# A one-core transformer layer (attention plus experts): the softmax denominators move behind the first quarter of the value products, with three smaller moves

## The chip, the cores and the metric

The kernel runs on one core of a Trainium2 chip. The metric is the device time of one execution in microseconds (us), as a median of runs. The engines are called TensorE (PE; PEld is its weight load), VectorE (DVE), ScalarE (ACT), GpSimd (POOL) and SyncE (SP, which here only issues DMAs). Each works through its own list of instructions in order and waits on semaphores for the others.

## The reference, cut to what matters

The input x is 4 batches of 512 tokens of 128 numbers. Everything is float32.

```python
xn = layernorm(x)
# attention, 16 heads of 64
q, k, v = xn @ Wq, xn @ Wk, xn @ Wv
probs = softmax(einsum('bind,bjnd->bijn', q, k) / 8, over j)
attn = einsum('bijn,bjnd->bind', probs, v) @ Wo
a = gamma * normalised(xn + attn) + beta
# 8 experts, the two best of a token, weighted
p = softmax(xn @ router_w.T); p = p on its two largest, over their sum
y = sum over experts e of p[e] * ((silu(xn @ gate[e] + gb[e]) * (xn @ up[e] + ub[e])) @ down[e] + db[e])
out = x + a + y
```

## The kernel before, in words

Attention is cut into 32 units: 4 batches (B) times 8 head pairs (NP); `u // NP` is the batch. Softmax needs three things in a unit: the maximum of each query's scores (one pass of products, `scores_for_max`, and `maximum` on DVE), the scores again with the maximum taken off (`scores`, `scores_shift`) and exponentiated by ACT in four blocks of keys, `kt` = 0 to 3 (`exponent`, L733), and the sum of the exponentials. float32 accuracy is had from matmuls on rounded parts: q, k, x and the weights are held as a `hi` and a `lo` half.

The four engines' loops are staggered, and all are written out by hand in `unit(u)` of each engine. Unit u of PE holds: scores and shift of u in four blocks, with the maximum's products of u+1 behind each block; q and k of u+2 (`project`); one slice of v; the output projection of u-2 (`output_share`, L441); the transpose of the maxima of u+1 (`turn_max`, L394); the denominators of u-1 (`denominators`, L426 or L432); and the value products of u-1 in four quarters (`values`, L416, two heads side by side).

The denominators' way is this. POOL adds the four blocks of exponentials (`first_sums` L1192, `other_sums` L1200 and L1204). ACT and DVE split these sums into two float16 parts (`round_sums` L720, `lower_sums` L923); units 0 to 3, 29 and 31 (`WHOLE`) skip this. PE sums over the partitions into bank 7 of PSUM (L432). ACT then takes a logarithm and exp(-x) of it (`guess_inverse`, L726 and L728), and DVE does a Newton step (`invert` L912, `invert_more` L917). DVE's queue goes on with `lower_sums` of u, the rest of its unit, and at the head of its next unit with `normalise` (L932), which makes `o_norm` out of the value products in bank 6 and the inverse.

Banks 6 and 7 are also where `scores_for_max(u+1, 1)` writes. So in PE's unit u the second block of the maximum's products (L388, `kt` = 1) waits for `o_ready` of u-2, that is for `normalise(u-2)` at the head of DVE's unit u. In what follows this is called the bank wait.

Other work rides along. Units 3 to 11 of POOL prepare the experts' weights (`take_last_row` L1228, `split` L1233), and in units 5 to 11 POOL waits for `sums_split`, DVE's L923, before that. Units 9 to 16 of POOL work out the routing (`extra`), units 17 to 28 scatter rows. DVE works out the variances for the attention's last layernorm (`base_variances`: twice two `bn_stats`, L1007, then four `bn_aggr`, L1013, and L1016), before each unit's end. At the head of unit 30 (`HOST`) all engines run the experts. At the end, DVE and POOL add the experts' outputs `y_in` to `rest` (`sum_y` L1051 on DVE, L1489 on POOL), and the last unit's output is projected and normalised.

At the very start PE repeats a meaningless matmul (`keep_warm`, L624), 12 times ahead of the first four transposes and three times behind them.

Of the kernel before, what the change touches and what calls it, by code (L numbers as in the profile page):

```python
# [30 lines left out]
FILL = 3  # L31
# [4 lines left out]
def layer_kernel(nc: bass.Bass, x, wq, wk, wv, wo, gamma, beta, router_w,  # L36
# [5 lines left out]
    with ExitStack() as ctx:  # L42
# [147 lines left out]
        xt_lo_ready = sem("xt_lo_ready")  # L190
        rows_turned = sem("rows_turned")
# [136 lines left out]
        def _(pe):  # L328
# [21 lines left out]
            def route_logits(b, bank):  # L350
                pe.wait_ge(xt_lo_ready, b + 1)
                for t in range(TB * b, TB * b + TB):
                    at, tok = 2 * E * (t % TB), slice(P * t, P * t + P)
                    both = rw_parts[:, :, :].rearrange("p a e -> p (a e)")
                    pe.matmul(psum[:, bank, at:at + 2 * E], xt_hi[:, tok], both, start=True, stop=False)
                    mm = pe.matmul(psum[:, bank, at:at + E], xt_lo[:, tok], rw_parts[:, 0, :], start=False, stop=True)
                mm.then_inc(logits_ready, 1)

            def project(u):
                b, pair = u // NP, u % NP  # L360
                tok, cols = slice(S * b, S * b + S), slice(P * pair, P * pair + P)
                if pair == 0:
                    pe.wait_ge(*((xt_lo_ready, b + 1) if u else (xt_hi_ready, 1)))
                if u == 0:
                    pe.wait_ge(w_hi_begun, 1)
                if u == 2:
                    pe.wait_ge(w_split_all, 1)
                for which, bank in ((1, k_bank), (0, q_bank)):
                    if u == 1 and which == 0:
                        scores_for_max(0, 0)  # L370
                    o = psum[:, bank + 2 if u == 1 else bank, :]
                    pe.matmul(o, wqk_hi[:, which, cols], xt_hi[:, tok], start=True, stop=False)  # L372
                    if u == 0 and which:
                        pe.wait_ge(w_split, 1)
                    pe.matmul(o, wqk_lo[:, which, cols], xt_hi[:, tok], start=False, stop=False)  # L375
                    if u == 0 and which:
                        pe.wait_ge(xt_lo_ready, 1)
                    pe.matmul(o, wqk_hi[:, which, cols], xt_lo[:, tok], start=False, stop=True).then_inc(qk_ready, 1)  # L378
# [79 lines left out]
            def unit(u):  # L458
                more = u + 1 < UNITS
                for kt in range(TB):  # L460
# [24 lines left out]
                    if more:  # L485
                        if kt == 0:
                            if u == 0:
                                pe.wait_ge(v_kept, len(FIRST))
                            if 3 <= u <= 5:
                                pe.wait_ge(xt_lo_ready, u - 1)  # L490
# [24 lines left out]
                if u >= 1:  # L515
# [14 lines left out]
                if u >= 1:  # L530
                    for kt in range(TB):
# [3 lines left out]
                        values(u - 1, kt)  # L535

# [91 lines left out]
            turn(0, turn_bank)  # L628
            keep_warm(FILL)
            project(0)  # L630
# [27 lines left out]
        def _(act):  # L658
# [38 lines left out]

            def copy_xt(b, bank):
                act.wait_ge(xt_turned, b + 1)
# [36 lines left out]
            def unit(u):  # L736
# [15 lines left out]
                if u in (13, 21, 29):  # L752
                    base_inverse_root((u - 13) // 8)
# [63 lines left out]
            copy_xt(0, turn_bank)  # L817
# [13 lines left out]
        def _(dve):  # L831
# [36 lines left out]

            def lower_xt(b, bank):
                dve.wait_ge(xt_hi_ready, b + 1)  # L870
# [63 lines left out]
            def unit(u):  # L934
# [27 lines left out]
                if u == HOST:  # L962

                    sum_y(B - 1)
                    sum_y(B - 2)
# [6 lines left out]
                if u >= 10 and (u - 10) % 8 < 3 and u < HOST:  # L972
                    base_variances((u - 10) // 8, (u - 10) % 8)
# [194 lines left out]
            lower_xt(0, turn_bank)  # L1168
# [10 lines left out]
            normalise(LAST - 1)  # L1179
            invert(LAST)  # L1180
# [430 lines left out]
```

## Time and profile before

| | before |
|---|---|
| median of 3 runs | 500.13 us (500.01 to 501.0) |
| the profiled execution | 499.9 us, span 498.2 us |
| PE busy | 479.8 us, 96% |
| PE weight load busy | 311.8 us, 63% |
| DVE busy | 405.0 us, 81% |
| ACT busy | 310.1 us, 62% |
| POOL busy | 383.4 us, 77% |
| DMA | 21.74 MB, mean 44 GB/s |

The profile is of one execution. The span is from its first to its last instruction, 1.7 us less than that execution's own time. The shares are means over stages that differ: start (to about 18 us), attention units (to about 390), experts (to about 459), and the last two units. Rows of a timeline give start, duration, engine, line, what is written and read, and in brackets how long the engine sat idle before and what released it.

### The profile page before, as it was taken

Reading aid. Unit: us, or ns where it says so; the run is one execution under the profiler, and the core shown is the slowest. Engines: PE = TensorE matmul, PEld = TensorE weight load, DVE = VectorE, ACT = ScalarE, POOL = GpSimd, SP = SyncE. Lnnn points to the kernel's source line nnn. Section 1 sums busy time; section 2 is a strip of 40 time slices with the busy share of each in tenths; the row PEclk is TensorE's granted clock in tenths of the full one; section 3 lists DMA queues with packets and bytes.
Section 4 is the critical chain, followed back from the end, with each engine's and each line's share of the span. In section 5 each row is a group of like instructions: output and inputs, shape, how many; then the busy total and the mean of one; then the engine's idle time right before and its main releaser. Section 6 shows DMA issues by size and latency. Waiting matters only on the chain.

```text
span 498.2 us, 8489 instructions
## 1 busy us (share of the span) xinstructions
PE 479.8 (96%) x2999; PEld 311.8 (63%) x2999; DVE 405.0 (81%) x656; ACT 310.1 (62%) x481; POOL 383.4 (77%) x331
## 2 busy tenths in 40 slices
PE   8999999999999999999999999999999998999974
PEld 5666656666665666666566666666665687887432
DVE  4878998888898998889988888888889765655765
ACT  4767667766776666666666676666667544445531
POOL 5997787777898785989988788788789654655782
PEclk9999999999999999999999999999999999999989
DMA  8940111111000003000000000000001222220601
GB/s 266 229 61 3 43 43 43 42 43 42 2 1 1 4 1 84 2 2 0 12 16 18 12 16 18 12 16 18 11 17 40 70 78 60 75 64 23 169 23 64
DMA packets 27662, 21.74 MB, mean 44 GB/s; under 512 B 3089, under 2 KB 25175, under 8 KB 27620
## 3 DMA queue, kind: packets, MB, share of 16 engines
q1 hardware_dynamic: 25348, 16.95, 14.0%
q0 software_dynamic: 2272, 4.24, 2.6%
q8 instruction: 25, 0.41, 0.4%
q14 instruction: 17, 0.14, 0.1%
HBM read 13.19 MB, written 8.40 MB: 43 GB/s over the span
## 4 chain that ended last, share of the span: by engine, by line
PE 69%; POOL 17%; DVE 4%; issue 4%; ACT 4%; another core or an unknown queue 0%; POOLq 0%; DVEq 0%; ACTq 0%
PE psum L416 14%; PE psum L401 13%; PE psum L388 5%; POOL psums L1204 4%; PE psum L407 4%; POOL psums L1192 4%; POOL psums L1200 4%; PE psum L441 3%; PE psum L594 3%; PE psum L372 3%; PE psum L571 2%; PE psum L378 2%; PE psum L375 2%; PE psum L580 2%; PE psum L432 2%
## 5 line engine op out<-in xcount | busy, mean ns | idle before, releaser
L733 ACT ACTIVATE probs<-psum 128x1024 f32<-128x1024 f32 x128 | 130.9, 1026 | 67.3 <-PE psum L407 59.1
L899 DVE TENSOR_REDUCE q_top<-psum 128x2 f32<-128x1024 f32 x128 | 151.3, 1222 | 9.9 <-PE psum L388 8.0
L416 PE MATMUL psum<-probs,v_now 128*64 128x512 f32 x512 | 116.9, 598 | 0.0
L1192 POOL TENSOR_TENSOR psums<-probs 128x1024 f32<-128x1024 f32 x32 | 76.7, 2396 | 32.8 <-ACT probs L733 31.8
L1204 POOL TENSOR_TENSOR psums<-psums 128x512 f32<-128x512 f32 x64 | 81.9, 1300 | 2.5
L1200 POOL TENSOR_TENSOR psums<-probs 128x1024 f32<-128x1024 f32 x32 | 76.6, 2393 | 2.0 <-ACT probs L733 1.7
L416 PEld LDWEIGHTS psum<-probs,v_now 128*64 128x64 f32 x512 | 35.6, 138 | 61.5 <-issue 57.7
L1355 POOL DMA_INDIRECT ys<-stage,home x39 | 38.2, 979 | 32.0 <-DVE stage L1137 21.1
L401 PE MATMUL psum<-q_hi,k_hi 64*128 64x512 f32 x256 | 56.3, 433 | 1.1 <-ACT probs L733 1.1
L388 PE MATMUL psum<-k_hi,q_hi 64*128 64x512 f32 x256 | 52.4, 400 | 0.8 <-DVE o_norm L932 0.7
L407 PE MATMUL psum<-shift,ones_r 64*128 64x512 f32 x256 | 51.3, 392 | 0.0
L401 PE MATMUL psum<-q_lo,k_hi 64*128 64x512 f32 x256 | 51.3, 392 | 0.0
L401 PE MATMUL psum<-q_hi,k_lo 64*128 64x512 f32 x256 | 51.1, 391 | 0.0
L401 PEld LDWEIGHTS psum<-q_hi,k_hi 64*128 64x128 f32 x256 | 24.1, 184 | 36.0 <-issue 24.1
L1348 POOL DMA_INDIRECT xs_sorted<-xn,pos x32 | 35.3, 1102 | 8.3 <-issue 6.6
L912 DVE TENSOR_TENSOR inverse<-psum,inverse 128x512 f32<-128x512 f32 x32 | 22.1, 692 | 22.6 <-ACT inverse L728 22.6
L726 ACT ACTIVATE inverse<-psum 128x512 f32<-128x512 f32 x32 | 19.1, 596 | 34.1 <-PE psum L432 26.8
L720 ACT ACTIVATE sums<-psums 128x512 f16<-128x512 f32 x52 | 32.4, 623 | 9.9 <-POOL psums L1204 9.9
L923 DVE SCALAR_TENSOR_TENSOR sums<-psums,sums 128x512 f16<-128x512 f32 x52 | 36.7, 744 | 0.2
L441 PEld LDWEIGHTS psum<-wo_sb,o_norm 128*128 128x128 f32 x240 | 31.4, 192 | 5.6 <-issue 2.9
L1128 DVE TENSOR_TENSOR sums<-psum,gated 128x256 f32<-128x256 f32 x39 | 16.5, 423 | 22.3 <-PE psum L580 10.0
L441 PE MATMUL psum<-wo_sb,o_norm 128*128 128x128 f32 x240 | 32.0, 276 | 2.6 <-DVE o_norm L932 2.5
(214 smaller groups left out, 925.8 us busy)
## 6 DMA issues: line engine op xcount, KB each, us to landing
xs_sorted<-sums SPq DMA_DIRECT2D x10, 260.0 KB, 8.5
xs_in<-xs_sorted SPq DMA_DIRECT2D x10, 260.0 KB
y_in<-ys SPq DMA_DIRECT2D x8, 256.0 KB, 4.7
rest<-in_L_attn_h_dram SPq DMA_DIRECT2D x4, 256.0 KB, 4.7
stage<-in_L_ffn_gate_w_dram SPq DMA_DIRECT2D x8, 128.0 KB, 2.1
acc<-in_L_ffn_gate_w_dram SPq DMA_DIRECT2D x8, 128.0 KB, 3.0
stage<-in_L_ffn_up_w_dram SPq DMA_DIRECT2D x8, 128.0 KB, 3.1
acc<-in_L_ffn_up_w_dram SPq DMA_DIRECT2D x8, 128.0 KB, 3.8
```

The costliest lines, as they stand in the source:

```text
L388: mm = pe.matmul(psum[:, mx_bank(qt) + h, :], q_hi[of, par, P * qt:P * qt + P], k_hi[of, par, :], start=True, stop=True)
L401: pe.matmul(psum[:, sc_bank + 2 * (kt % 2) + h, :], of_k[of, par, keys], of_q[of, par, :], start=(n == 0), stop=False)
L407: mm = pe.matmul(psum[:, sc_bank + 2 * (kt % 2) + h, :], ones_r[of, :], shift[of, u % 2, :], start=False, stop=True)
L416: mm = pe.matmul(o[DH * h:DH * h + DH, :], v_now[:, kt, at:at + DH], probs[:, par, kt, h, :], start=(kt == 0), stop=(kt == TB - 1))
L441: mm = pe.matmul(psum[:, bank, P * t:P * t + P], o_norm[:, P * t:P * t + P], wo_sb[:, u % NP, :], start=True, stop=True)
L733: act.activation(probs[:, u % 2, kt, :, :], psum[:, bank:bank + 2, :], ACT.Exp, scale=SCALE)\
L899: dve.tensor_reduce(tops[:, :, qt], psum[:, mx_bank(qt):mx_bank(qt) + 2, :], AX.X, ALU.max)\
L923: dve.scalar_tensor_tensor(out=sums_16[:, 1, h, :], in0=psums[:, u % 2, h, :], scalar=UP, in1=sums_16[:, 0, h, :], op0=ALU.mult, op1=ALU.s ...
L1192: pool.tensor_tensor(psums[:, par, :, :], probs[:, par, 0, :, :], probs[:, par, 1, :, :], ALU.add)\
L1200: pool.tensor_tensor(psums[:, 2, :, :], probs[:, par, 2, :, :], probs[:, par, 3, :, :], ALU.add)\
L1204: pool.tensor_tensor(psums[:, par, h, :], psums[:, par, h, :], psums[:, 2, h, :], ALU.add)\
L1355: pool.indirect_dma_start(out=ys[:, :], out_offset=bass.IndirectOffsetOnAxis(ap=home[:, i:i + 1], axis=0), in_=y_out[:, i % 4, :], in_offs ...
```

## The change

Four things move.

1. In units 9 to 28 PE's `denominators(u-1)` no longer stands ahead of the value products but behind their first quarter.
2. The first batch is transposed, rounded and projected in two halves of 256 tokens (`turn_first`, `copy_first`, `lower_first`, `project_first`), and one warm matmul in place of three stands behind the transposes.
3. DVE's variances of batch 0 move from units 10 to 12 to units 15 to 17; ACT's logarithm and exponential for them move from unit 13 to 18. Those of batches 1 and 2 stay where they were (18 to 20, 26 to 28, and on ACT 21 and 29).
4. `sum_y(B - 2)` (two additions of 128x512) leaves DVE's unit 30 and stands behind `normalise(LAST - 1)`, ahead of `invert(LAST)`.

```diff
-FILL = 3
+FILL = 1
...
+            def turn_first(half):
+
+                for k in range(2 * half, 2 * half + 2):
+                    pe.wait_ge(xn_ready, k + 1)
+                    mm = pe.transpose(psum[:, turn_bank - half, P * k:P * k + P], xn[:, k, 0:D], ident[:, :])
+                mm.then_inc(half_turned, 1)
+
+            def project_first():
+
+                pe.wait_ge(w_hi_begun, 1)
+                of = ((1, k_bank), (0, q_bank))
+                for half in range(2):
+                    tok = slice(256 * half, 256 * half + 256)
+                    pe.wait_ge(half_ready, half + 1)
+                    for which, bank in of:
+                        pe.matmul(psum[:, bank, tok], wqk_hi[:, which, 0:P], xt_hi[:, tok], start=True, stop=False)
+                    pe.wait_ge(w_split, 1)
+                    for which, bank in of:
+                        pe.matmul(psum[:, bank, tok], wqk_lo[:, which, 0:P], xt_hi[:, tok], start=False, stop=False)
+                    pe.wait_ge(half_lowered, half + 1)
+                    for which, bank in of:
+                        mm = pe.matmul(psum[:, bank, tok], wqk_hi[:, which, 0:P], xt_lo[:, tok], start=False, stop=True)
+                        if half:
+                            mm.then_inc(qk_ready, 1)
...
-                if u >= 1:
+                if u >= 1 and not 9 <= u < HOST - 1:
                     if last(u):
                         pe.wait_ge(o_ready, u - 1)
                     denominators(u - 1)
...
                         values(u - 1, kt)
+                        if kt == 0 and 9 <= u < HOST - 1:
+
+                            denominators(u - 1)
...
             keep_warm(WARM)
-            turn(0, turn_bank)
+            turn_first(0)
+            turn_first(1)
             keep_warm(FILL)
-            project(0)
+            project_first()
             project(1)
...
+            def copy_first(half):
+                tok = slice(256 * half, 256 * half + 256)
+                act.wait_ge(half_turned, half + 1)
+                act.activation(xt_hi[:, tok], psum[:, turn_bank - half, tok], ACT.Copy).then_inc(half_ready, 1)
...
-                if u in (13, 21, 29):
-                    base_inverse_root((u - 13) // 8)
+                if u in (18, 21, 29):
+                    base_inverse_root((18, 21, 29).index(u))
...
+            def lower_first(half):
+                tok = slice(256 * half, 256 * half + 256)
+                dve.wait_ge(half_ready, half + 1)
+                mm = dve.tensor_tensor(xt_lo[:, tok], psum[:, turn_bank - half, tok], xt_hi[:, tok].bitcast(F32), ALU.subtract)
+                mm.then_inc(half_lowered, 1)
...
                 if u == HOST:

                     sum_y(B - 1)
-                    sum_y(B - 2)
...
-                if u >= 10 and (u - 10) % 8 < 3 and u < HOST:
-                    base_variances((u - 10) // 8, (u - 10) % 8)
+                for b, first in enumerate((15, 18, 26)):
+                    if first <= u < first + 3:
+                        base_variances(b, u - first)
...
             normalise(LAST - 1)
+            sum_y(B - 2)
             invert(LAST)
```

TensorE's list in a unit of the middle, before: behind the output projection and the transpose of the maxima come the denominators (four float16 matmuls) and then the eight value products.

```order
488 L441 MATMUL psum<-wo_sb,o_norm 128x128 x4
489 L394 MATMUL psum<-ident,q_top 128x128
490 L432 MATMUL psum<-sums,parts 64x512 x4
491 L416 MATMUL psum<-probs,v_now 64x512 x8
492 L401 MATMUL psum<-q_hi,k_hi 128x512 x2
```

The same place in the changed kernel, whose line numbers differ:

```order
491 L463 MATMUL psum<-wo_sb,o_norm 128x128 x4
492 L416 MATMUL psum<-ident,q_top 128x128
493 L438 MATMUL psum<-probs,v_now 64x512 x2
494 L454 MATMUL psum<-sums,parts 64x512 x4
495 L438 MATMUL psum<-probs,v_now 64x512 x6
496 L423 MATMUL psum<-q_hi,k_hi 128x512 x2
```

The four float16 matmuls moved behind the first two of the eight value products; nothing else in the unit moved.

VectorE's list at the end of the program, before, from the last split of sums to the last inverse:

```order
449 L923 SCALAR_TENSOR_TENSOR sums<-psums,sums 128x512 x2
450 L1051 TENSOR_TENSOR rest<-rest,y_in 128x512 x4
451 L932 TENSOR_TENSOR o_norm<-psum,inverse 128x512
452 L996 TENSOR_TENSOR xn<-xn,psum 128x4x128
453 L912 TENSOR_TENSOR inverse<-psum,inverse 128x512
454 L917 SCALAR_TENSOR_TENSOR inverse<-inverse 128x512
455 L932 TENSOR_TENSOR o_norm<-psum,inverse 128x512
456 L912 TENSOR_TENSOR inverse<-psum,inverse 128x512
457 L917 SCALAR_TENSOR_TENSOR inverse<-inverse 128x512
```

And in the changed kernel:

```order
449 L961 SCALAR_TENSOR_TENSOR sums<-psums,sums 128x512 x2
450 L1089 TENSOR_TENSOR rest<-rest,y_in 128x512 x2
451 L970 TENSOR_TENSOR o_norm<-psum,inverse 128x512
452 L1034 TENSOR_TENSOR xn<-xn,psum 128x4x128
453 L950 TENSOR_TENSOR inverse<-psum,inverse 128x512
454 L955 SCALAR_TENSOR_TENSOR inverse<-inverse 128x512
455 L970 TENSOR_TENSOR o_norm<-psum,inverse 128x512
456 L1089 TENSOR_TENSOR rest<-rest,y_in 128x512 x2
457 L950 TENSOR_TENSOR inverse<-psum,inverse 128x512
458 L955 SCALAR_TENSOR_TENSOR inverse<-inverse 128x512
```

Two of the four additions to `rest` moved five instructions down, between the last but one `normalise` and the last unit's inverse.

## Rows read from the trace of the kernel before

**Rows 1.** The page's part 4: the chain that ended last, by engine.

```profile
PE 69%; POOL 17%; DVE 4%; issue 4%; ACT 4%; another core or an unknown queue 0%; POOLq 0%; DVEq 0%; ACTq 0%
```

**Rows 2.** Timeline of units 23 and 24, all engines: start, us, engine, line.

```profile
312.05 0.62 PE L432 MATMUL psum<-sums,parts 128*64 128x512 f16 x4
312.51 3.60 PE L416 MATMUL psum<-probs,v_now 128*64 128x512 f32 x16
312.72 0.60 ACT L726 ACTIVATE inverse<-psum 128x512 f32<-128x512 f32 x1 [0.96 <-PE psum L432]
...
315.38 1.28 DVE L923 SCALAR_TENSOR_TENSOR sums<-psums,sums 128x512 f16<-128x512 f32 x2
316.58 0.68 DVE L932 TENSOR_TENSOR o_norm<-psum,inverse 128x512 f32<-128x512 f32 x1
...
318.23 0.40 PE L388 MATMUL psum<-k_hi,q_hi 64*128 64x512 f32 x2
```

**Rows 3.** Timeline, units 19 and 29: o_norm and the bank wait's matmul.

```profile
255.72 0.67 DVE L932 TENSOR_TENSOR o_norm<-psum,inverse 128x512 f32<-128x512 f32 x1
...
257.28 0.40 PE L388 MATMUL psum<-k_hi,q_hi 64*128 64x512 f32 x2
...
378.03 0.69 DVE L932 TENSOR_TENSOR o_norm<-psum,inverse 128x512 f32<-128x512 f32 x1
...
379.20 0.40 PE L388 MATMUL psum<-k_hi,q_hi 64*128 64x512 f32 x2
```

**Rows 4.** Timeline, unit 12: the variances ahead of o_norm.

```profile
168.99 0.47 DVE L1007 BATCH_NORM_STATS2 stats<-acc 128x6 f32<-128x128 f32 x2
...
169.57 0.67 DVE L932 TENSOR_TENSOR o_norm<-psum,inverse 128x512 f32<-128x512 f32 x1
...
170.30 0.50 PE L388 MATMUL psum<-k_hi,q_hi 64*128 64x512 f32 x2
```

**Rows 5.** Timeline, unit 15: o_norm and the bank wait's matmul.

```profile
206.75 0.68 DVE L932 TENSOR_TENSOR o_norm<-psum,inverse 128x512 f32<-128x512 f32 x1
...
207.86 0.40 PE L388 MATMUL psum<-k_hi,q_hi 64*128 64x512 f32 x2
```

**Rows 6.** Timeline, units 16 to 18: the same two, and a Newton step between.

```profile
218.58 0.68 DVE L932 TENSOR_TENSOR o_norm<-psum,inverse 128x512 f32<-128x512 f32 x1
...
220.06 0.42 PE L388 MATMUL psum<-k_hi,q_hi 64*128 64x512 f32 x2
...
228.76 1.25 DVE L917 SCALAR_TENSOR_TENSOR inverse<-inverse 128x512 f32<-128x512 f32 x1
...
231.50 0.68 DVE L932 TENSOR_TENSOR o_norm<-psum,inverse 128x512 f32<-128x512 f32 x1
...
232.26 0.47 PE L388 MATMUL psum<-k_hi,q_hi 64*128 64x512 f32 x2
...
244.81 0.50 PE L388 MATMUL psum<-k_hi,q_hi 64*128 64x512 f32 x2 [0.20 <-DVE o_norm L932]
```

**Rows 7.** Timeline, units 9 and 10: POOL behind DVE's split sums.

```profile
142.33 1.64 DVE L923 SCALAR_TENSOR_TENSOR sums<-psums,sums 128x512 f16<-128x512 f32 x2
...
144.05 1.30 POOL L1233 TENSOR_TENSOR w_lo<-w_lo,w_hi 128x512 fp32r<-128x512 f32 x1 [0.63 <-DVE sums L923]
```

**Rows 8.** Timeline of the last two units.

```profile
474.52 2.75 DVE L1051 TENSOR_TENSOR rest<-rest,y_in 128x512 f32<-128x512 f32 x1
...
478.02 1.38 PE L441 MATMUL psum<-wo_sb,o_norm 128*128 128x128 f32 x8 [2.47 <-DVE o_norm L932]
...
479.55 2.50 POOL L1204 TENSOR_TENSOR psums<-psums 128x512 f32<-128x512 f32 x2
...
487.83 0.69 DVE L912 TENSOR_TENSOR inverse<-psum,inverse 128x512 f32<-128x512 f32 x1 [2.31 <-ACT inverse L728]
```

**Rows 9.** Busy time by stretch: length, engines, PE's granted clock, DMA share.

```profile
479.40:481.00 1.60, 1.60 (x6) 0.57 (x8) 0.69 (x1) 0.56 (x1) 1.52 (x3) 0.50 0.04 10
```

**Rows 10.** Timeline of the start, ACT: the first k rounded.

```profile
9.98 0.60 ACT L710 ACTIVATE k_hi<-psum 128x512 fp32r<-128x512 f32 x1 [0.80 <-PE psum L378]
```

More of the change, by code:

```diff
@@ L190, in layer_kernel @@
         xt_lo_ready = sem("xt_lo_ready")
+        half_turned = sem("half_turned")
+        half_ready = sem("half_ready")
+        half_lowered = sem("half_lowered")
         rows_turned = sem("rows_turned")
@@ L350, in route_logits @@
             def route_logits(b, bank):
-                pe.wait_ge(xt_lo_ready, b + 1)
+                pe.wait_ge(*((xt_lo_ready, b) if b else (half_lowered, 2)))
                 for t in range(TB * b, TB * b + TB):
@@ L362, in project @@
                 if pair == 0:
-                    pe.wait_ge(*((xt_lo_ready, b + 1) if u else (xt_hi_ready, 1)))
-                if u == 0:
-                    pe.wait_ge(w_hi_begun, 1)
+                    pe.wait_ge(xt_lo_ready, b)
                 if u == 2:
@@ L372, in project @@
                     pe.matmul(o, wqk_hi[:, which, cols], xt_hi[:, tok], start=True, stop=False)
-                    if u == 0 and which:
-                        pe.wait_ge(w_split, 1)
                     pe.matmul(o, wqk_lo[:, which, cols], xt_hi[:, tok], start=False, stop=False)
-                    if u == 0 and which:
-                        pe.wait_ge(xt_lo_ready, 1)
                     pe.matmul(o, wqk_hi[:, which, cols], xt_lo[:, tok], start=False, stop=True).then_inc(qk_ready, 1)
@@ L489, in unit @@
                             if 3 <= u <= 5:
-                                pe.wait_ge(xt_lo_ready, u - 1)
+                                pe.wait_ge(xt_lo_ready, u - 2)
                             if u == 2 or 6 <= u <= 8:
@@ L816, in _ @@
             round_wv(0)
-            copy_xt(0, turn_bank)
+            copy_first(0)
+            copy_first(1)
             round_wv(1)
@@ L867, in norm @@
                                              op0=ALU.subtract, op1=ALU.mult).then_inc(xn_ready, 1)
+            def lower_first(half):
[3 more added lines that the diff above has]
+                mm.then_inc(half_lowered, 1)
             def lower_xt(b, bank):
-                dve.wait_ge(xt_hi_ready, b + 1)
+                dve.wait_ge(xt_hi_ready, b)
                 dve.tensor_tensor(xt_lo[:, S * b:S * b + S], psum[:, bank, :],
@@ L1167, in _ @@
                .then_inc(w_split, 1)
-            lower_xt(0, turn_bank)
+            lower_first(0)
+            lower_first(1)
             lower(0, 1)
```

2 lines of the change are left out of this document (1 added, 1 removed).

## The prediction, made before the changed kernel was run

> **What bounds the kernel now.** I read the page's chain of waits first: 69% of it is TensorE and 17% POOL [rows 1]. So most attention units are as long as TensorE's list, and a shorter stretch waits for POOL. Of DVE's chain one must then ask how much slack it has, and that is read from the timeline, unit by unit, at one place: the bank wait, the L388 of the second block, which may not start before `o_norm` of two units earlier is finished.
>
> Take units 23 and 24. The denominators start at 312.05 and are done at 312.67; ACT's logarithm starts at 312.72; then come the exponential, `invert`, the Newton step, the two splits of sums, which end at 316.66, and `o_norm`, which ends at 317.26. The L388 starts at 318.23 [rows 2]. The gap is 0.97 us. In unit 12 the wait did bind: `o_norm` ended at 170.24 and L388 started at 170.30 [rows 4], so 0.06 of a gap is only the semaphore. The slack of an ordinary unit is 0.91. ACT's idle time ahead of its logarithm, 0.96 with the denominators as releaser [rows 2], says that this chain starts when the denominators end and not when ACT gets free.
>
> **Part 1, the denominators.** Nothing is added or removed. The 16 recorded passes of the eight value products take 3.60 from first start to last end [rows 2], so a quarter of them takes 0.86 to 0.90; I take 0.86. The denominators and everything behind them (logarithm, exponential, `invert`, the Newton step, both splits, a unit's variances, `o_norm`) come 0.86 later against TensorE. TensorE itself does the same work, and L388 waits if 0.86 is more than the slack. Ordinary units (14 and 22 to 26) have 0.91, so they lose nothing, by 0.05. Wherever DVE has more in its queue ahead of `o_norm`, TensorE stalls. Behind the stalled L388 stand all the rest of the unit's products, so a stall is paid in full; only the first L401 of the third block, which otherwise waits about 0.1 for ACT, gives back what restarting costs.
>
> - Units 19 to 21 and 27 to 29 come behind the variances that do not move. Their gaps run from 0.89 in the first to 0.48 in the last [rows 3] and are 3.66 together, less 6 x 0.06 is 3.30 of slack. Only 0.83 of it is in unit 19. Against 6 x 0.86 = 5.16 they stall 1.86 in sum.
> - Unit 15 has a gap of 0.43 (207.43 to 207.86) [rows 5], slack 0.37: it stalls 0.49.
>
> The splits are also what POOL waits for in units 5 to 11. In unit 10 POOL started L1233 at 144.05, behind a wait of 0.63 for the L923 pair that started at 142.33 and ended at 143.97 [rows 7]. There POOL is the chain, and its lateness goes on to the routing step for which DVE waits ahead of the next `o_norm`. Delayed by 0.86, less a little of the 0.36 by which that pair was longer than the usual 1.28 [rows 2, 7]: 0.77.
>
> **Part 3, the variances, in the same count.** They leave units 10 to 12. Two `bn_stats` take 0.47 [rows 4], of which 0.08 overlaps the next instruction, so each of the first two steps is worth 0.39; for the third (four `bn_aggr` and a `tensor_scalar`) I take 0.52, an estimate from the 0.46 to 0.57 by which the gaps of rows 3's kind shrink below the ordinary 0.97. Unit 11 waits for POOL, so it gets nothing. Unit 12 was waiting and is now 0.86 - 0.39 = 0.47 later. Unit 13 was waiting too: 0.86 - 0.52 = 0.34.
>
> They arrive in units 15 to 17, and so ahead of `o_norm` in units 16 to 18. Unit 16: gap 219.26 to 220.06 = 0.80 [rows 6], slack 0.74, load 0.86 + 0.39 = 1.25, stall 0.51. Unit 17: 232.18 to 232.26, slack 0.02 [rows 6]; there the Newton step took 1.25 where 0.69 is usual, since POOL was reading at the same time [rows 6]. I let 0.35 of that fall away with the new position: stall 1.25 - 0.02 - 0.35 = 0.88. Unit 18 waited for POOL's sums, with L388 at 244.81 after a wait of 0.20 [rows 6]; TensorE alone would have been there about 244.45. Now TensorE arrives 0.51 + 0.88 late and then has 0.91 of slack against 0.86 + 0.52, stall 0.47 with rounding: 244.45 + 1.39 + 0.47 + 0.06 = 246.37, which is 1.56 later than 244.81. Had the first two stalls been hidden by POOL altogether, only 0.5 would be left; that is the lower bound.
>
> ACT's two small instructions in unit 18 go into its 0.96 of idle time [rows 2], which the delay makes longer: nothing.
>
> Sum of parts 1 and 3: 1.86 + 0.49 + 0.77 + 0.47 + 0.34 + 1.56 = 5.49. Bounds: the denominators' 0.62 holds about 0.12 above two full passes; if that goes, the delay is 0.74 and some twelve stalls shrink by 0.12 each, and with unit 16 to 18 at their lower bound the sum is 3. If switching to float16 and back in the middle of the value products costs 0.1, the delay is 0.96, all ten or so stalls grow by 0.1 and seven ordinary units pass their slack by 0.05: 7.
>
> **Part 4, the end.** DVE's four additions L1051 take 0.69 each, but the fourth took 2.75, from 474.52 to 477.27 [rows 8]: POOL was reading its sums, and DVE had to wait until that instruction was over. `o_norm` of unit 29 followed, and TensorE stood idle 2.47 until 478.02 [rows 8]. With the pair for batch 2 gone `o_norm` is ready at 474.6, and TensorE goes on when ACT's third exponential is there, at about 475.7: 2.3 earlier. It also would not have slowed down: after the idle time the granted clock was 0.50, the lower level (1.2 GHz), between 479.40 and 481.00 [rows 9]; the eight passes of L441 took 1.38 [rows 8] where elsewhere they take 1.05.
>
> That is more than can be kept. POOL's last sums (two of 1.25 from 479.55, [rows 8]) hold up the last denominators, and the moved pair now stands ahead of the last `invert`, together with a Newton step, while POOL alternates with them. Put in order: Newton step of unit 30 asked for at 479.2, served 480.3 to 481.0; POOL's second sum 481.0 to 482.3; first L1051 482.3 to 482.9; POOL's first L1489 to 484.2; second L1051 to 484.9; last `invert` at 484.95 instead of 487.83 [rows 8]; then its Newton step waits once more, 0.55. Gain 2.88 - 0.55 = 2.3. Bounds: 4.0 without any such collision (denominators right behind POOL's sums), nothing if DVE is served last each time.
>
> The Trainium skill, "SBUF — State Buffer", section "Who interferes with whom", says that a DVE instruction with two SBUF inputs and a GpSimd instruction that reads SBUF exclude each other for the whole instruction. By that rule, the 2.75 is one such lock and my order of turns is right; the trace agrees with its 2.75 against 0.69. Were the port shared in proportion instead, the gain would be nearer 3.3.
>
> **Part 2, the start.** The halves let rounding and transposing overlap; `xt_lo` is complete about 0.4 earlier. But k and q now finish together, after twelve shorter products, at about 9.9, and ACT rounds k first, at 9.98 before [rows 10]. The chain goes through k, then q, then DVE's first maxima. Gain 0.1; bounds 0.4, and a loss of 0.3 if a matmul of 256 columns does not hide its weight load. One warm matmul less fills no gap that is longer than before.
>
> **The sum.** The profiled execution took 499.9. 499.9 + 5.5 - 2.3 - 0.1 = 503.0; the median of the runs is 0.2 above that execution, so 503.2; I say 503.1.
>
> **The rivals.**
>
> *The end outweighs the stalls (faster).* DVE's longer instructions of units 9 to 17 were long because POOL read beside them; 0.86 later many find POOL through. If nearly all of that falls away and the delay is 0.74, parts 1 and 3 cost 2.8; with the full 4.0 at the end and 0.4 at the start: 499.9 + 2.8 - 4.4 = 498.3, median 498.5. For it: the 1.25 in unit 17 [rows 6]. Against: in units 19 to 29 the Newton step has its usual length, and their 1.86 stands. It decides from where the stalls are less than the gain behind unit 30.
>
> *Ordinary units stall too.* Their margin is 0.05. A delay of 1.06 (float16 matmuls between quarters, as in the upper bound and 0.1 more) makes 7 x 0.15 and adds 0.2 to eleven stalls: 503.2 + 3.3 = 506.5. Nothing in the trace shows such a switch in the middle of units; behind the transpose it costs at most 0.1.
>
> *The end gives nothing.* The moved pair falls on POOL's sums and additions, and the last `invert` is no earlier: 503.2 + 2.3 = 505.5. Against it: before, that DVE stood idle 2.31 ahead of the last `invert` [rows 8], about what the pair needs.
>
> *The stalls stay small and cancel.* The delay finds 0.2 more slack than I read and POOL hides units 16 to 18: 3.0 - 2.4, about 500.7: no measurable change.
>
> **How the numbers follow.** A difference of 0.2%, 1.0 us, is about what a measurement of this kernel can tell from none. Forecast (501.2 to 505) 0.57; ordinary units too 0.10; end gives nothing 0.08; cancel 0.11; end outweighs 0.14. So slower 0.75, same 0.11, faster 0.14. The range for 8 in 10 leaves out half of the faster case and the far end of the slow ones: 499.2 to 506.2. The forecast's own range is 501.2 to 505.
>
> **What would show it.** Right: in units 19 to 21, 27 to 29 and 12 to 18 L388 has idle time released by `o_norm`, 0.3 to 0.9 each, and in units 22 to 26 almost none; the logarithm starts 0.86 later behind the transpose of the maxima; in unit 10 POOL waits about 1.4 for the splits; behind unit 30 TensorE's idle 2.47 is gone and its clock stays at the upper level. Wrong: if L388 shows no waits in units 19 to 29, part 1's delay is less than I took; if the end gains 4, the order of turns with POOL is wrong; if from unit 15 to unit 18 the kernel loses under 0.5, POOL hid the middle.

## The result, and the profile after

The changed kernel took 508.95 us, the median of ten runs, against 499.45 for the kernel before. Two of the ten runs were thrown far out, to 780 and 945 us, and are left out of the ratio; the median of the other eight is 508.4. The ratio is 1.0176, with a 95% interval of 1.0152 to 1.0201, so the loss is clear of noise. The profiled execution took 508.9 with a span of 507.2. The forecast was 503.1 with a range of 499.2 to 506.2: the direction was right, the loss is three times as large, and the time lies outside the range.

The page of the changed kernel, part 4 (share of the chain that ended last) and, from part 5, the group of the bank wait's matmul (line 388 is now line 410: busy us, mean ns, idle time ahead of it and its releaser):

```profile
PE 76%; DVE 11%; ACT 5%; issue 4%; POOL 4%; DVEq 0%; POOLq 0%; ACTq 0%
...
L410 PE MATMUL psum<-k_hi,q_hi 64*128 64x512 f32 x256 | 53.5, 412 | 9.0 <-DVE o_norm L970 7.8
```

Against [rows 1] DVE has gone from 4% to 11% of the chain. The bank wait's matmul now has 9.0 us of idle time, 7.8 of it behind `o_norm`. So TensorE does stall there, and where it does is a question for the timeline:

```profile
208.03 0.51 PE L410 MATMUL psum<-k_hi,q_hi 64*128 64x512 f32 x2 [0.49 <-DVE o_norm L970]
...
233.48 0.50 PE L410 MATMUL psum<-k_hi,q_hi 64*128 64x512 f32 x2 [0.48 <-DVE o_norm L970]
...
246.13 0.51 PE L410 MATMUL psum<-k_hi,q_hi 64*128 64x512 f32 x2 [0.26 <-DVE o_norm L970]
...
283.87 0.50 PE L410 MATMUL psum<-k_hi,q_hi 64*128 64x512 f32 x2 [0.27 <-DVE o_norm L970]
...
387.96 0.80 PE L410 MATMUL psum<-k_hi,q_hi 64*128 64x512 f32 x2 [5.50 <-DVE o_norm L970]
```

The first four are stalls of the kind forecast, in units 15, 17, 18 and 21. The last, in unit 29, is not: 5.50 us. DVE and POOL just ahead of it (timeline: start, us, engine, line; DVE's variances are those of batch 2, `small` takes the variance plus epsilon):

```profile
380.26 1.29 DVE L961 SCALAR_TENSOR_TENSOR sums<-psums,sums 128x512 f16<-128x512 f32 x2
381.46 0.37 DVE L1051 BATCH_NORM_AGGREGATE mv<-stats 128x2 f32<-128x6 f32 x4
381.87 5.44 DVE L1054 TENSOR_SCALAR small<-mv 128x4 f32<-128x4 f32 x1
387.22 0.68 DVE L970 TENSOR_TENSOR o_norm<-psum,inverse 128x512 f32<-128x512 f32 x1
...
381.49 0.97 POOL L1388 DMA_INDIRECT xs_sorted<-xn,pos  x1 [0.30 <-issue]
382.49 2.50 POOL L1423 TENSOR_TENSOR rest<-rest,gb 128x512 f32<-128x512 f32 x2
384.93 2.35 POOL L1232 TENSOR_TENSOR psums<-probs 128x1024 f32<-128x1024 f32 x1
393.60 2.38 POOL L1240 TENSOR_TENSOR psums<-probs 128x1024 f32<-128x1024 f32 x1 [6.32 <-ACT probs L764]
```

A `tensor_scalar` of four columns, DVE's smallest instruction in this unit, took 5.44 us. It ended at 387.31, when POOL's row of three instructions without a gap ended (384.93 + 2.35 = 387.28). The third of them, `first_sums`, has a semaphore wait for ACT's first two blocks in front, and these were done at 383.52 (ACT's timeline below): a wait that was already met did not break the row.

```profile
381.42 2.10 ACT L764 ACTIVATE probs<-psum 128x1024 f32<-128x1024 f32 x2 [1.49 <-issue]
```

The same place in the kernel before:

```profile
377.92 0.17 DVE L1016 TENSOR_SCALAR small<-mv 128x4 f32<-128x4 f32 x1
...
378.84 0.97 POOL L1348 DMA_INDIRECT xs_sorted<-xn,pos  x1 [0.30 <-issue]
379.84 2.53 POOL L1383 TENSOR_TENSOR rest<-rest,gb 128x512 f32<-128x512 f32 x2
382.33 2.36 POOL L1192 TENSOR_TENSOR psums<-probs 128x1024 f32<-128x1024 f32 x1
```

There it took 0.17, 1.9 us ahead of POOL's first addition. In the changed kernel it is asked for only 0.6 ahead of it: DVE's chain in this unit is some 4 us later than before, and POOL's scatters only 2.6.

TensorE's clock is lower behind the idle time. Busy time by stretch in the changed kernel (stretch, its length, busy time and instructions of PE, PEld, DVE, ACT, POOL, then PE's granted clock, DMA share, GB/s):

```profile
381.80:387.90 6.10, 0.66 (x6) 0.19 (x2) 6.07 (x4) 1.68 (x2) 5.45 (x4) 0.79 0.06 18
387.90:390.00 2.10, 2.04 (x10) 1.67 (x12) 2.10 (x3) 0.00 (x0) 0.00 (x0) 0.50 0.00 0
390.00:392.00 2.00, 2.00 (x14) 1.53 (x12) 1.24 (x2) 1.02 (x1) 0.00 (x0) 0.50 0.00 0
392.00:396.00 4.00, 4.00 (x27) 2.82 (x25) 3.12 (x5) 2.65 (x6) 2.38 (x1) 0.98 0.14 26
```

After the idle 5.5 the granted clock is 0.50, the lower level (1.2 GHz), until about 392; the passes are listed with 0.63 a pair where 0.40 is usual.

The table splits the difference of the two spans, 9.0 us, by stretch of the program. Up to unit 29 it goes by the start of the bank wait's matmul, unit by unit:

| stretch | changed less before, us | forecast |
|---|---|---|
| start, to unit 8 | -0.9 | -0.1 |
| units 9 to 28 | +3.9 | +5.05 |
| unit 29, to its first projection matmul | +7.6 | +0.44 |
| the experts' stage | +1.7 | 0 |
| the end | -3.4 | -2.3 |

Unit 29's 7.6 is 5.3 of the long `tensor_scalar` beyond its usual 0.17, 0.4 of the ordinary stall, and 1.9 of the lower clock (387.96 to 392.61 is 4.65; the same stretch took 2.75 before). The experts' 1.7 can't be told from chance. The code of that stage is the same in all kernels here. From its first to its last gate product (`w_hi` by `xst_hi`) it took 64.2 in the profiled execution of before, 66.3 in the changed kernel, and 67.0 in late_eps and in p2_only below, whose times are those of the kernel before.

So the theory that went into the experiments was this: the change costs some 5 us for being late, and part 1 pushes one small DVE instruction into POOL's row, which costs 5 to 7 more. The rivals: the long instruction waits for something else (the scatter on POOL's queue, `bn_aggr`'s results), or the loss is spread and would come in another form without it.

### The profile page after: what moved, and what is told of

It is laid out like the page before. It is cut to its first block, busy times and chain, and to the rows that moved or that the text cites. A ratio compares the mean times of both kernels' runs of the same rounds, so it can differ in the third digit from the quotient of the medians.

```text
span 507.2 us, 8499 instructions
## 1 busy us (share of the span) xinstructions
PE 481.0 (95%) x3003; PEld 311.0 (61%) x3003; DVE 403.5 (80%) x657; ACT 307.9 (61%) x482; POOL 380.7 (75%) x331
## 4 chain that ended last, share of the span: by engine, by line
PE 76%; DVE 11%; ACT 5%; issue 4%; POOL 4%; DVEq 0%; POOLq 0%; ACTq 0%
PE psum L438 14%; PE psum L423 14%; PE psum L410 6%; PE psum L463 5%; PE psum L429 4%; PE psum L398 4%; PE psum L605 3%; DVE sums L961 3%; PE psum L399 3%; PE psum L400 3%; PE psum L619 3%; PE psum L454 2%; PE psum L596 2%; DVE inverse L950 2%; DVE inverse L955 2%
## 5 line engine op out<-in xcount | busy, mean ns | idle before, releaser
L937 DVE TENSOR_REDUCE q_top<-psum 128x2 f32<-128x1024 f32 x128 | 149.5, 1217 | 8.0 <-PE psum L410 7.4
L438 PE MATMUL psum<-probs,v_now 128*64 128x512 f32 x512 | 120.3, 598 | 0.0
L438 PEld LDWEIGHTS psum<-probs,v_now 128*64 128x64 f32 x512 | 34.2, 136 | 52.0 <-issue 47.7
L410 PE MATMUL psum<-k_hi,q_hi 64*128 64x512 f32 x256 | 53.5, 412 | 9.0 <-DVE o_norm L970 7.8
L410 PEld LDWEIGHTS psum<-k_hi,q_hi 64*128 64x128 f32 x256 | 24.4, 186 | 24.7 <-DVE o_norm L970 14.7
L1388 POOL DMA_INDIRECT xs_sorted<-xn,pos x32 | 32.6, 1019 | 8.3 <-issue 6.7
L961 DVE SCALAR_TENSOR_TENSOR sums<-psums,sums 128x512 f16<-128x512 f32 x52 | 35.4, 721 | 0.0
L817 ACT ACTIVATE gated<-psum 128x256 f32<-128x256 f32 x39 | 15.0, 385 | 28.4 <-PE psum L598 24.0
```

Of the source, the lines that this page charges most:

```text
L410: mm = pe.matmul(psum[:, mx_bank(qt) + h, :], q_hi[of, par, P * qt:P * qt + P], k_hi[of, par, :], start=True, stop=True)
L438: mm = pe.matmul(o[DH * h:DH * h + DH, :], v_now[:, kt, at:at + DH], probs[:, par, kt, h, :], start=(kt == 0), stop=(kt == TB - 1))
L937: dve.tensor_reduce(tops[:, :, qt], psum[:, mx_bank(qt):mx_bank(qt) + 2, :], AX.X, ALU.max)\
L961: dve.scalar_tensor_tensor(out=sums_16[:, 1, h, :], in0=psums[:, u % 2, h, :], scalar=UP, in1=sums_16[:, 0, h, :], op0=ALU.mult, op1=ALU.s ...
```

## The experiments

A delta below is the end of `o_norm` in a unit, less that of the kernel before in its profiled execution; deltas follow lateness through the program. The kernel before had medians of 499.5 to 502.0 beside the different runs, so times are compared by their ratio to it and not directly. The numbers in brackets behind a ratio are its 95% interval.

**eps_reduce.** Batch 2's variances are copied by a reduction over one element; its epsilon is left out.

```diff
+                if b == 2:
+                    dve.tensor_reduce(small[:, 4, g], mv[:, g, 1].unsqueeze(2), AX.X, ALU.add).then_inc(base_var, 1)
+                    return
                 dve.tensor_scalar(small[:, 4, g], mv[:, g, 1], EPS, None, ALU.add).then_inc(base_var, 1)
```

> The changed kernel, but in unit 28 the addition of epsilon to batch 2's variances (a tensor_scalar on 128x4, 5.44 us long in the profile of after) is a tensor_reduce over one element; epsilon is left out there. Theory L (the tensor_scalar needs what it shares with POOL and gets it only when POOL's row of instructions ends): the reduce takes 0.2, o_norm of unit 27 is ready about 5.2 earlier, TensorE has no idle 5.5 in unit 29 and no slow clock behind it; 7.6 less than after, so about 1.5 above before: ratio to before 1.003, median about 501. Rival W (the instruction waits for its inputs or for memory traffic): the reduce waits just as long, ratio stays at 1.018.

Measured: 503.68, ratio 1.0033 (1.0009 to 1.0058), span 501.8. Timeline of this kernel, DVE and POOL at the same place:

```profile
381.93 0.16 DVE L1055 TENSOR_REDUCE small<-mv 128x4 f32<-128x4 f32 x1
...
381.55 0.97 POOL L1391 DMA_INDIRECT xs_sorted<-xn,pos  x1 [0.30 <-issue]
382.55 2.54 POOL L1426 TENSOR_TENSOR rest<-rest,gb 128x512 f32<-128x512 f32 x2
```

Asked at the same distance from POOL's addition, 0.62 ahead, the reduction takes 0.16. The delta in unit 29 is 4.0 instead of 9.2. Of the loss of 1.76% 0.33% is left: most of it hung on the form of one instruction of 128x4. The rest is the forecast's own mechanism, less what the end gives.

**beta_later.** The same from POOL's side: in unit 29 its two additions come behind its sums, so that an ACT wait stands between the scatter and the next work.

```diff
-                if u == HOST - 1:
-                    pool.wait_ge(sums_split, 2 * splits(u))
-                    add_beta(0, 2)
                 first_sums(u)
                 other_sums(u)
+                if u == HOST - 1:
+                    pool.wait_ge(sums_split, 2 * splits(u))
+                    add_beta(0, 2)
```

> The changed kernel, but POOL's two additions of beta in unit 29 stand behind its sums of that unit instead of ahead of them, so that POOL has no unbroken row of work beside the end of DVE's unit 28. Theory L: the tensor_scalar waits at most for one scatter or for nothing (under 1.5 us), 6 to 7.6 less than after, of which up to 2.6 comes back if POOL's later additions hold up the experts: 501 to 503.5. Rival W: no change of the 5.44, about 509 or more.

Measured: 503.04, ratio 1.0021 (0.9987 to 1.0056). Timeline of this kernel, DVE and POOL:

```profile
382.08 0.17 DVE L1054 TENSOR_SCALAR small<-mv 128x4 f32<-128x4 f32 x1
...
381.70 0.97 POOL L1388 DMA_INDIRECT xs_sorted<-xn,pos  x1 [0.31 <-issue]
383.82 2.40 POOL L1232 TENSOR_TENSOR psums<-probs 128x1024 f32<-128x1024 f32 x1 [1.15 <-ACT probs L764]
```

The `tensor_scalar` has its 0.17 back while POOL's indirect DMA is being issued beside it. So neither the scatter nor `bn_aggr` is what it waited for; the row that begins with the additions is.

**p1_only.** The kernel before with part 1 alone.

```diff
-                if u >= 1:
+                if u >= 1 and not 9 <= u < HOST - 1:
...
                         values(u - 1, kt)
+                        if kt == 0 and 9 <= u < HOST - 1:
+                            denominators(u - 1)
```

> The kernel before with part 1 alone. Theory (delay of 0.86 against slack, plus the lock in unit 28): start as before, units 10 to 28 about 4 to 5 longer (with stalls in units 11 to 13 and 19 to 21, 27 to 29), 7.6 in unit 29, end as before: 511 to 513, ratio 1.025. If the lock comes only with the other parts' times: 504.

Measured: 510.73, ratio 1.0197 (1.0136 to 1.0257), span 507.8. Deltas: -0.7 in unit 9, +1.2 in unit 13, +2.2 in 14, +1.5 in 18, +3.8 in 28, +9.4 in 29. Part 1 alone makes the whole loss, with the same long instruction (DVE's timeline of this kernel):

```profile
382.06 5.43 DVE L1018 TENSOR_SCALAR small<-mv 128x4 f32<-128x4 f32 x1
```

**no_p1.** The changed kernel without part 1: the two edits of p1_only taken back.

> The changed kernel with the denominators back in front of the value products; start, variances and end as changed. By the prediction's sum and the traces (start -0.9, end -3.4, variances between -0.5 and +1.5): 498.2 + 0 - 4.3 + 0.5 of span, ratio 0.992, about 495.5. If part 1 is not what costs, it stays above 505.

Measured: 497.67, ratio 0.9923 (0.989 to 0.9956), span 495.9: faster than the kernel before. Deltas: -0.8 in unit 11, -1.5 in 13, -0.8 in 16, -0.9 in 18. Part 3 gains 0.7 by leaving units 10 to 12 and gives almost as much back in units 15 to 17: it nets 0.1.

**no_p1_p3 and p2_only.** Parts 2 and 4, and part 2 alone (in the first, part 3 is taken back too; in the second, part 4 as well).

> Parts 2 and 4 alone. Part 3 gained 0.75 in units 12 and 13 and lost 0.7 by unit 17 in no_p1, so leaving it out changes 0.1: ratio 0.992, span 495.5 to 496.5. If part 3 did carry a gain: 497.

> Part 2 alone, the start in halves. The prediction said 0.1, bounds -0.3 to 0.4; the traces after it: unit 8 is 0.78 to 0.87 earlier in the runs with it, but 0.69 earlier in the run that has part 1 alone, so its own share should be 0.1 to 0.2 and the rest the start of a run: span 497.3 to 498.1, ratio within 0.998 to 1.002. If it is worth the whole 0.8: from the first bn_stats to unit 0's first score 0.8 less than before (14.7), not 0.2.

Measured: 500.24, ratio 0.9967 (0.9938 to 0.9996), and 501.75, ratio 1.0011 (0.998 to 1.0042). For the first I had expected 0.992, the ratio of no_p1. Their intervals overlap, and up to unit 28 the two traces differ by 0.2 (deltas -0.8 and -1.0), so the rest of that difference stays unexplained.

The whole time does not tell part 2 from nothing; the trace of the start does, a little. From the first transpose to the first score of unit 0 it is 10.72 on average in ten traces with part 2 (10.54 to 10.89) and 10.98 in four without (10.86 to 11.07): part 2 is worth about 0.26. The rest of the start's 0.9 is how long the warming matmuls hold the first transpose, which varies from 6.46 to 7.16 between executions. Between p2_only and no_p1_p3 lies part 4, 0.4%, with intervals that overlap. TensorE's last but one group of output projections shows what part 4 takes away, first in p2_only, then in no_p1_p3:

```profile
480.34 1.13 PE L463 MATMUL psum<-wo_sb,o_norm 128*128 128x128 f32 x8 [2.50 <-DVE o_norm L967]
```

```profile
479.18 1.16 PE L463 MATMUL psum<-wo_sb,o_norm 128*128 128x128 f32 x8 [0.20 <-ACT probs L761]
```

In every trace with part 4 this idle time is 0.18 to 0.20. Without it, it is 2.47 to 2.50 in three traces and 0.2 in two others (p1_only and late_eps). In these two DVE's four additions took 2.74 together, and POOL's next instruction started behind them or in their last 0.55. So part 4 takes away a wait that comes only with some timings.

**late_variances.** no_p1 with the variances moved again, to places where DVE's chain has slack.

```diff
-                if u in (18, 21, 29):
-                    base_inverse_root((18, 21, 29).index(u))
+                if u in (21, 25, 29):
+                    base_inverse_root((21, 25, 29).index(u))
...
-                for b, first in enumerate((15, 18, 26)):
+                for b, first in enumerate((18, 22, 26)):
```

> Parts 2 and 4, denominators at their old place, and the variances of batch 0, 1, 2 in units 18 to 20, 22 to 24, 26 to 28. Slack theory: the units behind 18 to 28 have 0.9 of slack and take 0.4 to 0.5 of load, so nothing stalls there, and units 11 to 13 and 16 to 18 are free of them: 0.4 below no_p1 (495.9 of span), so 495 to 496, ratio 0.990 to 0.992. If the slack is used up elsewhere: the same as no_p1 or 0.5 above it.

Measured: 498.81, ratio 0.9934 (0.9903 to 0.9965). Deltas -1.1 in unit 13, -0.7 in 18, -0.7 in 28. It is not to be told apart from no_p1; both are faster than the kernel before and the changed kernel.

**late_eps.** The test in the other direction: the kernel before, where nothing is late, with four repeated `bn_stats` (0.87 us, results unchanged) ahead of batch 2's `bn_aggr`.

```diff
+                if b == 2:
+                    for t in range(TB * b, TB * b + TB):
+                        dve.bn_stats(stats[:, t, :], att_tile(t)).then_inc(base_step, 1)
+                    done += TB
+                    dve.wait_ge(base_step, done)
                 for t in range(TB * b, TB * b + TB):
                     dve.bn_aggr(mv[:, t, :], stats[:, t, :]).then_inc(base_step, 1)
```

> The kernel before, with nothing changed but four more bn_stats (0.87 us, repeated work) in DVE's queue ahead of the last step of batch 2's variances in unit 28. Lock theory: the tensor_scalar is asked for at 378.8, beside POOL's third scatter and with its row of additions queued behind, and waits until 384.7 or later; o_norm of unit 27 about 6.5 later, ratio 1.012 to 1.016, about 506 to 507. Rival (a delay costs only what exceeds the slack of 0.42): 0.45, ratio 1.001.

Measured: 500.52, ratio 0.9994 (0.9954 to 1.0034). My expectation missed. Timeline of this kernel, DVE and POOL:

```profile
378.55 0.20 DVE L1021 TENSOR_SCALAR small<-mv 128x4 f32<-128x4 f32 x1
...
378.56 0.97 POOL L1353 DMA_INDIRECT xs_sorted<-xn,pos  x1 [0.31 <-issue]
379.55 2.54 POOL L1388 TENSOR_TENSOR rest<-rest,gb 128x512 f32<-128x512 f32 x2
```

The instruction was asked for 1.0 ahead of POOL's addition and went through, beside a scatter. I had expected it to be kept out there already. The distance to the addition was left to test, so the next step was two more `bn_stats`.

**late_eps_more.** The same with six.

> The kernel before with six more bn_stats (about 1.35 us, repeated work) ahead of the last step of batch 2's variances in unit 28. The four of the earlier run moved the tensor_scalar to 378.55, 1.0 ahead of POOL's first addition, and it was not kept out; in after it came 0.62 ahead and was. Now it should come 0.5 ahead. Lock theory: 5 us and more of waiting, span 504 to 507, TensorE idle over 5 us in unit 29 with the lower clock behind. Rival (the lock needs the denominators in their new place): 0.2 us, span 500 to 500.5.

Measured: 508.48, ratio 1.012 (1.008 to 1.016). Timeline of this kernel, DVE and POOL (its profiled execution, 512.69, was the longest of its five):

```profile
379.20 5.29 DVE L1025 TENSOR_SCALAR small<-mv 128x4 f32<-128x4 f32 x1
384.40 0.68 DVE L932 TENSOR_TENSOR o_norm<-psum,inverse 128x512 f32<-128x512 f32 x1
...
379.68 2.48 POOL L1392 TENSOR_TENSOR rest<-rest,gb 128x512 f32<-128x512 f32 x2
382.12 2.33 POOL L1201 TENSOR_TENSOR psums<-probs 128x1024 f32<-128x1024 f32 x1
```

Some 0.6 us of lateness more, and the kernel before, otherwise untouched, gets 5.29 in the same place: asked 0.48 ahead of POOL, served when the row ends at 384.45. The delta in unit 29 is 6.4, against 0.6 in late_eps. It is a cliff and not a slope.

**eps_two_inputs and beta_gap.** What kind of DVE instruction is kept out, and for how long. In the first the epsilon is added by an instruction with two SBUF inputs; in the second POOL waits on its own semaphore after each of its additions.

```diff
+                if b == 2:
+                    dve.scalar_tensor_tensor(out=small[:, 4, g], in0=mv[:, g, 1], scalar=EPS, in1=mv[:, g, 1], op0=ALU.add, op1=ALU.max)\
+                       .then_inc(base_var, 1)
+                    return
```

```diff
                         .then_inc(beta_added, 1)
+                    pool.wait_ge(beta_added, b + 1)
```

> The changed kernel with the addition of epsilon for batch 2 as scalar_tensor_tensor, (v + eps) max v, two inputs in SBUF. If this form waits its turn as the Newton steps did, one POOL instruction at most: 0.2 to 1.5 us long and o_norm 4 to 5 earlier than in after, span 501 to 503. If every form that needs the shared port is kept out until POOL's row ends: 5.4 again, span 507.

> The changed kernel, with POOL waiting for its own semaphore after each addition of beta, so that a gap of about 0.1 stands between its instructions. If the tensor_scalar is kept out only because POOL's instructions follow each other without a gap, it gets in after the first: about 1.9 us long, span 503 to 504. If POOL takes what it needs again before DVE can, 5.4 again, span 507.

Measured, in one execution each: 509.59 with a span of 507.8, and 507.65 with a span of 505.9. DVE and POOL of eps_two_inputs:

```profile
381.76 5.43 DVE L1055 SCALAR_TENSOR_TENSOR small<-mv 128x4 f32<-128x4 f32 x1
...
382.38 2.48 POOL L1427 TENSOR_TENSOR rest<-rest,gb 128x512 f32<-128x512 f32 x2
```

DVE, POOL and PE's stall of beta_gap, and its clock behind the stall (columns as above):

```profile
381.77 1.94 DVE L1054 TENSOR_SCALAR small<-mv 128x4 f32<-128x4 f32 x1
...
382.40 2.63 POOL L1423 TENSOR_TENSOR rest<-rest,gb 128x512 f32<-128x512 f32 x2
...
384.36 0.50 PE L410 MATMUL psum<-k_hi,q_hi 64*128 64x512 f32 x2 [2.01 <-DVE o_norm L970]
...
388.66 0.50 PE L398 MATMUL psum<-xt_hi,wqk_hi 128*128 128x512 f32 x1
...
385.00:387.00 2.00, 2.00 (x14) 1.52 (x12) 1.82 (x3) 0.68 (x1) 1.92 (x2) 0.52 0.00 0
```

The form with two inputs is kept out exactly as long. With a gap in POOL's row DVE gets in at the gap, at 383.71 instead of 387.31, 3.6 earlier. So what lasts is POOL's unbroken row, not the DVE instruction and not one POOL instruction. The lower clock is there behind the 2.01 of idle time too: from 384.36 to the first projection matmul at 388.66 it is 4.30, where it is 2.75 in the kernel before. The span came out 2 us worse than I expected, but not in unit 29, whose first projection matmul comes 3.95 earlier than in the changed kernel (388.66 against 392.61). The other 2.65 were lost behind it, in the experts' stage (67.5, against 66.3) and the end, which differ by as much between kernels with the same code there.

**second_quarter.** eps_reduce with the denominators one quarter later still. This tests the forecast's own reckoning of delay against slack, in the ordinary units, which had lost nothing.

```diff
-                        if kt == 0 and 9 <= u < HOST - 1:
+                        if kt == 1 and 9 <= u < HOST - 1:
```

> The changed kernel with the harmless form of unit 28 (epsilon left out, as tensor_reduce) and the denominators behind the second quarter, 1.72 behind their old place. Theory (delay against slack): now every unit is beyond its slack; units 22 to 26 and 14 lose 0.8 each, the others 0.86 more each, POOL hides 2 to 3 of it: 13 to 16 above the version with the first quarter, ratio 1.03 to 1.035, about 516. Rival (the stalls are TensorE's switching to float16 and back, not the delay): the same as with the first quarter, 503.

Measured: 519.41, ratio 1.0359 (1.0277 to 1.0442). PE of an ordinary unit in this kernel:

```profile
326.39 0.60 PE L454 MATMUL psum<-sums,parts 128*64 128x512 f16 x4
...
331.60 0.50 PE L410 MATMUL psum<-k_hi,q_hi 64*128 64x512 f32 x2 [0.60 <-DVE o_norm L970]
```

Deltas 12.7, 13.5, 14.3, 15.1 and 15.9 in units 22 to 26: each ordinary unit now loses 0.8, about the whole second quarter, as it should once the slack is used up. The rival, that TensorE's switch to float16 and back is what costs, would have left the time of eps_reduce.

## Why the prediction was wrong, and where it was right

**What bounds the kernel.** This was right. The place read, the bank wait behind `o_norm`, is where TensorE lost its time.

**The delay and the ordinary units.** The size was right. In the changed kernel the logarithm starts 1.75 behind the transpose of the maxima against 0.87 before: a delay of 0.88, where 0.86 was taken. In units 22 to 26 `o_norm` still ends 0.14 to 0.15 ahead of the matmul, where 0.06 would be a wait: the slack of 0.91 [rows 2] held, with 0.08 to spare. The matmul gets later by 0.02 to 0.04 a unit all the same; what costs that isn't shown.

**Units 19 to 21 and 27, 28.** The mechanism was right and the size near. From unit 18 to 22 the matmul gets 0.93 later and over units 27 and 28 0.67, together 1.60; the forecast's 1.86 less the 0.44 of unit 29 is 1.42. The sign that it named, 0.3 to 0.9 of idle time in each of these units, was mostly not there: the profile shows such idle time only in unit 21 (0.27) and in unit 29. The stalls are seen in the starts of the matmuls.

**Unit 29: the step that failed.** The forecast gave this unit 0.44, by subtracting slack from delay. It measured 7.6. This step priced the delayed variances as if each DVE instruction kept its length wherever it landed. It asked how much later `o_norm` would be, and not what on POOL the instructions ahead of `o_norm` would land beside: its rows of unit 29 [rows 3] hold DVE and TensorE alone. Yet the profile had the parts: the `tensor_scalar` at 377.92 and POOL's row of additions from 379.84, 1.9 behind it. The delay of 0.86 alone would have left 1.0 between them, which late_eps shows to be enough. To see that 0.6 was likely, the lateness of DVE's chain had to be set against that of POOL's (DVE came 3.95 later, POOL's scatter 2.65). So the place called for a rival with a price of 5, and it had none. The runs showed in its place 5.3 of waiting for POOL's row and 1.9 of lower clock. The forecast did name this kind of wait, but only in unit 17 [rows 6] and at the end of the program [rows 8], and there as a turn of one instruction.

**Units 9 to 18.** The stalls were right in kind and somewhat too dear. Units 9 to 11 lost 0.25 where 0.77 was forecast. POOL does wait 1.23 for the split sums, against 0.63 in [rows 7] and the 1.4 forecast. Timeline of the changed kernel:

```profile
143.72 1.29 POOL L1273 TENSOR_TENSOR w_lo<-w_lo,w_hi 128x512 fp32r<-128x512 f32 x1 [1.23 <-DVE sums L961]
```

But little of that came through to DVE. Units 12 and 13 lost 0.37 against a forecast of 0.81. Unit 15 lost 0.73 against 0.49, but unit 14, taken for an ordinary one, had given back 0.30. From unit 15 to 18 the kernel lost 1.15 instead of 1.56. The missing 0.4 is the size of what changed in DVE's instructions that POOL's reading had lengthened: the forecast let 0.35 of that fall away, and 0.75 did, 0.18 in unit 16 and 0.57 in unit 17. In unit 17 the Newton step took 1.25 before [rows 6] and the splits 1.64 (DVE's timeline of before):

```profile
229.94 1.64 DVE L923 SCALAR_TENSOR_TENSOR sums<-psums,sums 128x512 f16<-128x512 f32 x2
```

In the changed kernel the same two are:

```profile
230.19 0.90 DVE L955 SCALAR_TENSOR_TENSOR inverse<-inverse 128x512 f32<-128x512 f32 x1
231.01 1.42 DVE L961 SCALAR_TENSOR_TENSOR sums<-psums,sums 128x512 f16<-128x512 f32 x2
```

For all of units 9 to 28 it is 3.9 against 5.05.

**Part 4.** The size was off: 3.4 against 2.3, within its bounds of nothing and 4.0. TensorE's idle 2.47 [rows 8] is gone, as forecast. The moved pair did meet POOL, but cost less than reckoned. Timeline of the changed kernel's end:

```profile
493.93 2.66 DVE L1089 TENSOR_TENSOR rest<-rest,y_in 128x512 f32<-128x512 f32 x2
...
494.32 3.41 POOL L1529 TENSOR_TENSOR rest<-rest,y_in 128x512 f32<-128x512 f32 x2
...
496.83 0.69 DVE L950 TENSOR_TENSOR inverse<-psum,inverse 128x512 f32<-128x512 f32 x1 [0.24 <-ACT inverse L759]
```

The pair fills the time in which DVE stood idle for 2.31 [rows 8]. It ended at 496.59, and DVE still waited 0.24 for ACT before the last inverse, so the pair did not hold that up; the Newton step behind it took 0.71, without the 0.55 of waiting that the forecast took off. From the experts' last matmul to DVE's end it is 33.0 to 35.5 in the nine traces with part 4 (mean 34.5) and 34.0 to 38.8 in the five without (mean 36.1, or 35.4 without the 38.8 of late_eps_more). So part 4 is worth 0.9 to 1.7 on average, the two groups overlap, and 3.4 is partly the luck of one pair of executions.

**Part 2.** It gave 0.26 where 0.1 was taken, within its bounds; the feared price of the 256-column matmuls was not there (the twelve took 1.50, from 7.80 to 9.30; ACT's rounding of k, at 9.98 in [rows 10], starts at 9.38).

**What kept the small instruction out.** The `tensor_scalar` took 5.44 us (5.43 in p1_only), and the `tensor_reduce` 0.16 at the same distance from POOL. The Trainium skill, "SBUF — State Buffer", section "Who interferes with whom", counts `tensor_scalar` among the operations that can contend for the port pair shared with GpSimd and says of `tensor_reduce` on trn2 that it never contends. The trace agrees with both. The Trainium skill says in the same section that whoever issues first gets the pair "for the whole instruction". Here the measurement differs and decides: DVE's instruction, whose record starts first, was served not at the end of POOL's first instruction, after 1.9, but at the end of POOL's row, after 5.4, and after 1.94 only when a semaphore wait broke the row. The runs show which forms were kept out, when and for how long; that the ports are the cause they do not show by themselves.

## What to carry to other kernels

When a change makes one engine's chain later by a fixed amount, slack against delay gives the small stalls well, but it is only half of the reckoning: list every small DVE instruction on that chain, and look what POOL does just behind its new start (here 0.5 to 0.6 us), above all where POOL has several instructions in a row without a wait that really holds it. A tiny `tensor_scalar` there can cost the whole row, and the clock after it; a `tensor_reduce` in its stead or another place for POOL's work takes this away, and a wait that breaks POOL's row shortens it. And time the parts of a bundle apart: without part 1 the rest of this change is 0.8% faster than the kernel before (no_p1).

## What the runs showed of the hardware

- DVE was kept out for as long as POOL's unbroken row lasted (5.29 to 5.44 us in four kernels: the changed one, p1_only, eps_two_inputs and late_eps_more; one of POOL's additions takes 1.25), and for 1.94 with a gap behind the row's first instruction (beta_gap, one execution).
- It is kept out already when it asks 0.48 to 0.62 ahead of POOL's recorded start, and goes through at 1.0 and more. Why the claim stands ahead of the recorded start isn't shown; recorded spans of POOL may simply start late. An indirect DMA's issue on POOL beside it did not keep it out (0.17 in beta_later, 0.20 in late_eps).
- Idle time of 2.0 and of 5.5 us on TensorE were both followed by some microseconds at a granted clock of 0.50 to 0.52.
- The experts' stage took 64.2 to 67.5 in the fourteen profiled executions, all with the same code there; a change of 1 us can't be read from it.
